# The second pair's LN1 and queries moved into the prologue, the first C before the row factors, and LN1 of later pairs one slot sooner, in a gated cross-attention and expert kernel

## The chip, the cores and the metric

One Trainium2 chip, one of its cores. The metric is the device time of one execution in microseconds (us); the kernel before took 172.43 us (median of 3 runs, 171.98 to 172.49). About 0.3% (0.5 us) is what a measurement of this kernel can tell from no change.

## What is computed

x and ctx are 8 x 256 x 128 (batch, tokens, width), 8 heads of width 16. Cut to what matters here:

```python
q = layernorm(x)                                   # LN1
ig, fg = [q, ctx, ctx] @ igate_w.T + igate_b, [q, ctx, ctx] @ fgate_w.T + fgate_b
F = cumsum(log_sigmoid(fg)); log_D = tril(F_s - F_t + ig_t)
m = max_t(log_D); D = exp(log_D - m)
C = (q @ ctx.T) / sqrt(16) * D                     # per head, causal
h = (C / (max(|sum_t C|, exp(-m)) + 1e-6)) @ ctx   # per head
x1 = x + headnorm(h) * norm_w
x2 = layernorm(x1)                                 # LN2
gate = top4(softmax(x2 @ router_w.T))              # 16 routed experts, 2 shared
out = x1 + sum_e gate_e * gelu(x2 @ up_e.T) @ down_e.T + shared experts
```

The change touches only LN1, q, and the order of the first steps up to C.

## The kernel before

**Tiles.** The 8 batches are worked on as 4 pairs (`PAIRS`) of 512 tokens, four 128-token tiles (`PTILES`) each. Attention runs in 16 units (`UNITS`): unit u is four heads of batch u // 2. After them 36 chunks of the expert part follow. Engines are programmed separately, each by one instruction stream in a fixed order, and they meet on semaphores alone. Each stream has a prologue and then a loop over slots v; pair i owns slots 4i to 4i+3 (r = v % 4).

**Steps of a pair.** `first_stats` (DVE, the mean and variance of x), `first_rstd` (ACT, Ln and Exp on four columns), `first_shift` (DVE), `first_norm` (ACT, four 128x128 activations into `xhat`), `turn_queries` (PE, four transposes of `xhat` into the PSUM bank `pS`), `take_queries` (ACT, `pS` to `qT`), `gates` (PE, 16 small products), `take_gates` (ACT, softplus in four activations), `gate_rows` (DVE: nF, Grow, the scan Mrow, the low parts of Gst and Mst, FM, negc), `high_rows` (ACT, the high parts of Gst and Mst), `row_factors` (ACT: two exponentials into `rowq`, one into `erow`), `turn_rows` (PE, these into `pS` as two products and two transposes) and `read_rows` (DVE, from `pS` into `qdec` and `tokq`). For pair 0 `first_norm` makes half of the tiles and DVE the other half.

**Steps of a unit.** `exponents` (PE, into the two banks `pE`), `decay` (ACT, D = exp of `pE`), `causal` (POOL, a mask over D), `products` (PE, queries by keys into the two banks `pQK`), `weigh` (DVE, C = pQK * D), `heads` (PE). `pE` and `pQK` hold one unit each, so `exponents(u+1)` waits for `decay(u)`, and `products(u+1)` for `weigh(u)`. Once in a batch there are `weigh_values` (DVE), `make_state` (PE) and `mask_state` (DVE).

**Order around the change.** PE's prologue: `WARM_UP` (four products over zeros), `turn_queries(0)`, `gates(0)`, `products(0)`, `WARM_GATES` more products over zeros, `exponents(0)`, `turn_rows(0)`; then slot v: `exponents(v+1)`, `make_state` where v is even, `turn_heads` where it is odd, `gates(i+1)` at r = 1, `heads(v-1)`, `products(v+1)`, `turn_queries(i+1)` at r = 0, `turn_rows(i+1)` at r = 3. ACT's slot 4i: `decay`, `take_heads(v-1)`, `first_norm(i+1)`, `take_queries(i+1)`. DVE's prologue ends with `gate_rows(0)`, `first_stats(1)`, `read_rows(0)`, `weigh_values(0)`, and slot 0 begins with `weigh(0)`. SP issues the loads: `load_pair(i)` (x, the transposed ctx, ctx), then `load_keys(i)` (eight copies into the zeroed `keys`). POOL's prologue: zeroing, `values(0)`, `causal(0)`, `values(1)`.

Of the kernel before, what the change touches and what calls it, by code (L numbers as in the profile page):

```python
# [17 lines left out]
P = 128  # L18
BATCH, SEQ, DIM = 8, 256, 128
HEADS, HD = 8, 16  # L20
# [39 lines left out]
def build(nc, x, ctx_rows, ctx_cols, consts, up_w, down_w, out):  # L60
    with ExitStack() as stack:
# [259 lines left out]

        WARM_UP, WARM_GATES, HOLD = 4, 1, 2
        PIECES = 3
# [15 lines left out]
        def gates_psum(i):  # L339
            return pH[1][:, 2 * P:4 * P] if i == 0 else pS[:, 0:2 * P]  # L340

        def up_bank(n):
            if n % 3 == 2:
                return pH[1][:, :]
            k = 2 * (n % 3)
            return pE[:, k:k + 2, :, :].rearrange("p h k s -> p (h k s)")
# [8 lines left out]
        def _(sp):  # L355
# [3 lines left out]

            def load_pair(i):  # L360
                t = slice(i * PTILES, (i + 1) * PTILES)
                sp.dma_start(x_sb[:, t, :], xr[i]).then_inc(x_loaded[i], 16)
                sp.dma_start(ctxT[:, i * PTOK:(i + 1) * PTOK],
                             ctx_cols[:, i * PTOK:(i + 1) * PTOK]).then_inc(ctxT_loaded[i], 16)
                sp.dma_start(ctx_sb[:, t, :], cr[i]).then_inc(ctx_loaded[i], 16)
# [8 lines left out]

            load_pair(0)
            load_keys(0)
            load_pair(1)
            load_keys(1)
            sp.dma_start(up_sb[:, :], up_w).then_inc(weights_loaded, 16)
            sp.dma_start(down_sb[:, :, :], down_w).then_inc(weights_loaded, 16)  # L380
            for i in range(2, PAIRS):
                load_pair(i)
                load_keys(i)
# [34 lines left out]
        def _(pool):  # L418
            def values(i):

                t = slice(i * PTILES, (i + 1) * PTILES)
                pool.wait_ge(ctx_loaded[i], 16)
                if i >= 2:
                    pool.wait_ge(hT_in_psum, 4 * (i - 1))
                nc.gpsimd.tensor_copy(vx[:, i % 2, :, :, 0:HD],
                                      ctx_sb[:, t, :].rearrange("p t (h d) -> p t h d", d=HD)).then_inc(vx_ready, 1)

            def causal(u):
# [68 lines left out]
            nc.gpsimd.memset(keys[:, :, PTOK:], 0.0).then_inc(keys_zeroed, 1)  # L497
            values(0)
            causal(0)
            values(1)  # L500
# [28 lines left out]
        def _(act_e):  # L529
# [9 lines left out]
            def first_norm(i):  # L539

                act_e.wait_ge(ln1_shift, i + 1)
                if i:
# [40 lines left out]

            def row_factors(i):

                act_e.wait_ge(gate_steps, GATE_STEPS * i + NEGC_STEP)
                if i:
                    act_e.wait_ge(rows_in_psum, i)
                nc.scalar.activation(rowq[0:SPAN, 0:P], Grow[:, 0:P], ACT.Exp, bias=negc[:, :])
                nc.scalar.activation(rowq[ROW_LO:BOTH, :], FM[:, :], ACT.Exp, scale=-1.0)  # L590
                nc.scalar.activation(erow[:, :], Mrow[:, P:SEQ], ACT.Exp, scale=-1.0,
                                     bias=Mrow[:, P - 1:P]).then_inc(row_exps, 1)
# [117 lines left out]
            take_queries(0)  # L710
            take_gates(0)
            high_rows(0)
            row_factors(0)
            decay(0)
            first_rstd(1)
            for v in range(SLOTS):
# [17 lines left out]
                if 1 <= v < UNITS:  # L734
                    take_heads(v - 1)
                if r == 0 and i + 1 < PAIRS:
                    first_norm(i + 1)
                    take_queries(i + 1)
                if r == 2 and i + 1 < PAIRS:
                    high_rows(i + 1)  # L740
                    row_factors(i + 1)
                if v < UNITS and v in TAKE_X2:
# [39 lines left out]
        def _(pe):  # L782


            def turn_queries(i):
                pe.wait_ge(xhat_ready, i + 1)
                if i == 0:
                    pe.wait_ge(xhat_half, 1)
                if i:
                    pe.wait_ge(rows_read, i)  # L790
# [23 lines left out]
            def turn_rows(i):  # L814


                pe.wait_ge(row_exps, i + 1)
                if i == 0:
                    pe.wait_ge(rows_loaded, 16 * 6)
                if i == 3:  # L820
                    pe.wait_ge(x2T_ready, 1)
                for bb in range(2):
                    nc.tensor.matmul(pS[:, bb * P:(bb + 1) * P], spread[:, bb * P:(bb + 1) * P],
                                     erow[:, :], start=True, stop=True)
                for k in range(TILES):
                    last = nc.tensor.transpose(pS[:, 256 + P * k:256 + P * k + BOTH],
                                               rowq[:, k * P:(k + 1) * P], ident[0:BOTH, 0:BOTH])
                last.then_inc(rows_in_psum, 1)
# [73 lines left out]
            def turn_heads(u):  # L902
                b, q = divmod(u, 2)
                pe.wait_ge(hT_ready, u + 1)
                if q == 0 and b:
                    pe.wait_ge(norm_steps, NORM_STEPS * (b - 1) + N_SCALED)
# [132 lines left out]
            for _ in range(WARM_GATES):  # L1039
                nc.tensor.matmul(up_bank(0), zeros[:, 0:P], zeros, start=True, stop=True)  # L1040
            exponents(0)
            turn_rows(0)

            def router_products(v):
# [8 lines left out]
            for v in range(SLOTS):  # L1053
                i, r = divmod(v, 4)
                if v + 1 < UNITS:
                    exponents(v + 1)
                if v % 2 == 0 and v < UNITS:
                    make_state(v // 2)
                if v % 2 == 1 and 3 <= v < UNITS:
                    turn_heads(v - 3)  # L1060
# [5 lines left out]
                if 1 <= v <= UNITS:  # L1066
                    heads(v - 1)
                if v + 1 < UNITS:
                    products(v + 1)
                if r == 0 and i + 1 < PAIRS:  # L1070
                    turn_queries(i + 1)
                if r == 3 and i + 1 < PAIRS:
# [31 lines left out]
        def _(dve):  # L1104
# [47 lines left out]
            def read_rows(i):  # L1152
                dve.wait_ge(rows_in_psum, i + 1)
                if i >= 2:
                    dve.wait_ge(hT_in_psum, 4 * (i - 1))
                nc.vector.tensor_tensor(qdec[:, i % 2, :, :], pS[:, 0:2 * P].rearrange("p (b s) -> p b s", b=2),
                                        qT[:, i % 2, :].rearrange("p (b s) -> p b s", b=2)[:, :, P:SEQ], ALU.mult)
                nc.vector.tensor_copy(tokq[:, i % 2, :, :, :],
                                      pS[:, 256:512].rearrange("p (k x v) -> p k x v", k=TILES, x=4)[:, :, :, 0:HEADS]
                                      ).then_inc(rows_read, 1)  # L1160
# [192 lines left out]
            nc.vector.tensor_copy(sel[:, :, :], selrow[:, :, :].rearrange("p b h -> p (b h)").unsqueeze(2).to_broadcast([P, ROWS, P]))  # L1353
            nc.vector.tensor_copy(esel[:, :, :], const("selcol").unsqueeze(2).to_broadcast([P, EXPERTS, HID]))
            dve.wait_ge(pool_consts, 1)
            gate_rows(0)
            first_stats(1)
            read_rows(0)
            weigh_values(0)
            for v in range(SLOTS):  # L1360
# [7 lines left out]
                if v == UNITS:  # L1368
# [6 lines left out]
                    head_variance(LAST)  # L1375
                if v < UNITS:
                    weigh(v)
                if 0 < n < NCHUNK and n % CHUNKS < CHUNKS - 1:
                    weigh_experts(n)
                if r == 0 and i + 1 < PAIRS:  # L1380
                    first_shift(i + 1)
                for j in range(LATE, PAIRS):
# [95 lines left out]
```

## Time and profile before

| | us |
|---|---|
| median of 3 runs (lowest, highest) | 172.43 (171.98, 172.49) |
| the profiled execution, its own time | 170.94 |
| its span, first to last instruction | 169.20 |
| outside the span (170.94 - 169.20) | 1.74 |
| PE busy, 89% of the span | 150.1 |
| DVE busy, 67% | 113.9 |
| ACT busy, 65% | 110.0 |
| POOL busy, 59% | 99.4 |

The page gives the span in 40 slices of 4.23 us. The attention units run from about 15 to 101 us, and the expert part from there on. A "granted clock" of 1.00 is TensorE at 2.4 GHz, one of 0.50 at 1.2 GHz.

Durations of the steps, read in the timeline (first start to last end; where PE has two, the first is at a granted clock of 0.50, the second at 1.00):

| step | us |
|---|---|
| PE exponents | 2.07 / 1.20 |
| PE turn_rows | 1.76 / 1.04 |
| PE make_state | 1.02 / 0.59 |
| PE turn_queries, products | 0.66, 1.16 |
| PE gates, heads | 1.07, 1.20 |
| ACT decay, erow, take_queries | 1.02, 0.40, 0.60 |
| ACT first_norm of four tiles | 1.63 |
| ACT first_rstd (both) | 0.52 |
| DVE first_stats (both) | 1.27 |
| DVE weigh | 1.21 |
| DVE read_rows, weigh_values | 0.63, 0.43 |
| DVE mask_state, first_shift | 0.42, 0.15 |
| POOL causal | 1.09 |

### The profile page before, as it was taken

How to read it: one execution, taken by the hardware profiler on the slowest of the kernel's cores; microseconds unless marked ns; L12 is line 12 of the kernel's file. 1: busy time of each engine (PE TensorE's matmuls, PEld its weight loads, DVE VectorE, ACT ScalarE, POOL GpSimd, SP SyncE). 2: the span in 40 equal slices, each digit the busy share in tenths (PEclk: the TensorE clock that was granted, in tenths of full speed). 3: DMA queues.
4: the chain of work that ended last, by engine and by line, in shares of the span. 5: the costliest groups of instructions: out<-in, count | busy, mean ns of one | idle time of the engine just before them, and what ended most of it. 6: DMA issues, size and time to landing. Idle time of an engine off the chain costs nothing.

```text
span 169.2 us, 3460 instructions
## 1 busy us (share of the span) xinstructions
PE 150.1 (89%) x1141; PEld 108.6 (64%) x1141; DVE 113.9 (67%) x335; ACT 110.0 (65%) x232; POOL 99.4 (59%) x102
## 2 busy tenths in 40 slices
PE   6994989897998879979999979969978999999991
PEld 2344867674776667759586547637847888887840
DVE  1559573989599997997799998643359434643611
ACT  3354478456776559957548467559698877777801
POOL 8600362222380824929979478749784797987910
PEclk9997599999999999998799999999999999999998
DMA  5979970000000000000000000000000894996102
GB/s 161 266 206 323 267 187 4 0 0 6 4 0 0 0 4 0 4 2 0 4 2 0 6 0 0 2 0 0 4 0 8 200 229 79 231 231 159 48 14 62
DMA packets 10864, 11.47 MB, mean 68 GB/s; under 512 B 1200, under 2 KB 7360, under 8 KB 10848
## 3 DMA queue, kind: packets, MB, share of 16 engines
q1 hardware_dynamic: 10608, 10.69, 24.8%
q10 hardware_dynamic: 240, 0.57, 1.1%
q8 instruction: 9, 0.15, 0.4%
q14 instruction: 7, 0.06, 0.1%
HBM read 10.14 MB, written 1.11 MB: 67 GB/s over the span
## 4 chain that ended last, share of the span: by engine, by line
PE 50%; DVE 20%; issue 11%; POOL 8%; ACT 7%; DMA 3%; DVEq 0%; ACTq 0%; POOLq 0%
PE pQK L863 3%; PE pE L840 3%; DMA x_sb<-x 3%; PE pE L844 3%; POOL D L432 3%; PE pE L977 2%; ACT xhat L546 2%; PE pE L978 2%; PE pE L979 2%; PE pT L1005 2%; DVE C L1179 2%; DVE Mrow L1138 2%; PE pT L1007 2%; PE pT L1006 2%; PE pH L1005 2%
## 5 line engine op out<-in xcount | busy, mean ns | idle before, releaser
L432 POOL TENSOR_SCALAR_AFFINE_SELECT D<-D 128x1024 f32<-128x1024 f32 x16 | 18.1, 1132 | 39.8 <-ACT D L598 39.8
L1179 DVE TENSOR_TENSOR C<-pQK,D 128x1024 f32<-128x1024 f32 x16 | 19.4, 1210 | 4.9 <-PE pQK L863 4.2
L685 ACT ACTIVATE sel<-spares 128x512 fp32r<-128x512 f32 x29 | 18.2, 626 | 4.3 <-PE pH L1007 2.4
L598 ACT ACTIVATE D<-pE 128x1024 f32<-128x1024 f32 x16 | 16.3, 1016 | 5.3 <-PE pE L844 5.2
L1316 DVE TENSOR_TENSOR spares<-pQK,spares 128x512 f32<-128x512 f32 x16 | 10.9, 683 | 11.9 <-PE pQK L960 6.7
L863 PE MATMUL pQK<-qT,keys 32*128 32x128 f32 x256 | 18.6, 282 | 0.1
L863 PEld LDWEIGHTS pQK<-qT,keys 32*128 32x128 f32 x256 | 15.6, 186 | 4.1 <-issue 4.1
L840 PE MATMUL pE<-sel,Gst 128*128 128x256 f32 x64 | 12.6, 323 | 4.7 <-DVE Gst L1142 4.7
L487 POOL TENSOR_TENSOR Mst<-spares,sel 128x512 fp32r<-128x512 f32 x10 | 13.0, 1300 | 5.6 <-ACT sel L685 5.6
L487 POOL TENSOR_TENSOR Gst<-spares,sel 128x512 fp32r<-128x512 f32 x10 | 12.9, 1293 | 3.0 <-ACT sel L685 2.8
L840 PEld LDWEIGHTS pE<-sel,Gst 128*128 128x128 f32 x64 | 9.4, 206 | 6.8 <-DVE Gst L1142 6.2
L487 POOL TENSOR_TENSOR sel<-spares,sel 128x512 fp32r<-128x512 f32 x9 | 11.6, 1292 | 0.4 <-ACT sel L685 0.3
L605 ACT ACTIVATE hT<-pH 128x256 f32<-128x256 f32 x16 | 6.1, 379 | 8.8 <-PE pH L898 8.7
L844 PE MATMUL pE<-Mst,sel 128*128 128x256 f32 x64 | 11.4, 306 | 0.0
L977 PE MATMUL pE<-x2hi,up_hi 128*128 128x512 f32 x24 | 10.7, 444 | 0.0
L629 ACT ACTIVATE x2hat<-x_sb,shift,rstd 128x128 f32<-128x128 f32 x16 | 6.8, 485 | 4.8 <-DVE shift L1247 4.8
L844 PEld LDWEIGHTS pE<-Mst,sel 128*128 128x128 f32 x64 | 9.7, 211 | 0.0
L1316 DVE TENSOR_TENSOR spares<-pQK,keys 128x512 f32<-128x512 f32 x8 | 5.5, 690 | 6.0 <-ACT pQK L675 6.0
L978 PE MATMUL pE<-x2lo,up_hi 128*128 128x512 f32 x24 | 9.5, 395 | 0.0
L979 PE MATMUL pE<-x2hi,up_lo 128*128 128x512 f32 x24 | 9.5, 394 | 0.0
L895 PE MATMUL pH<-qdec,state 128*128 128x128 f32 x32 | 8.1, 337 | 0.0
L1032 PE MATMUL pE<-D 128*128 128x512 f32 x8 | 6.8, 1029 | 1.5 <-DVE D L1331 1.5
(194 smaller groups left out, 397.9 us busy)
## 6 DMA issues: line engine op xcount, KB each, us to landing
keys<-gate_rows_hbm SPq DMA_DIRECT2D x8, 256.0 KB, 5.6
x_sb<-x SPq DMA_DIRECT2D x4, 256.0 KB, 4.6
ctxT<-ctx_cols SPq DMA_DIRECT2D x4, 256.0 KB, 5.3
ctx_sb<-ctx_rows SPq DMA_DIRECT2D x4, 256.0 KB, 5.7
keys<-ctx_cols SPq DMA_DIRECT2D x32, 32.0 KB, 3.7
D<-gate_rows_hbm SPq DMA_DIRECT2D x4, 256.0 KB, 4.7
C<-gate_rows_hbm SPq DMA_DIRECT2D x4, 256.0 KB, 6.9
out<-spares SPq DMA_DIRECT2D x3, 256.0 KB, 6.1
```

What stands on the lines that cost most here:

```text
L432: nc.gpsimd.affine_select(out=d, in_=d, pattern=[[0, UHEADS * TILES], [1, P]], compare_op=ALU.is_ge, fill=0.0, base=0, channel_multiplier= ...
L487: nc.gpsimd.tensor_tensor(gact_lo[n % 3], gact[n % 4], gact_hi[n % 3].bitcast(F32), ALU.subtract).then_inc(gact_lo_ready, 1)
L598: nc.scalar.activation(D[:, u % 2, :, :, :].rearrange("p h k s -> p (h k s)"), pE[:, :, :, :].rearrange("p h k s -> p (h k s)"), ACT.Exp). ...
L685: nc.scalar.activation(gact_hi[n % 3], gact[n % 4], ACT.Copy).then_inc(gact_hi_ready, 1)
L840: nc.tensor.matmul(pE[:, 2 * half:2 * half + 2, k, :], Gst[:, i % 2, k * P:(k + 1) * P], sel[:, r:r + 2, :], start=(k == 0), stop=False, s ...
L844: last = nc.tensor.matmul(pE[:, j, :, :], sel[:, bb * HEADS + q * UHEADS + j, :], Mst[:, i % 2, :], start=False, stop=True, skip_group_che ...
L863: last = nc.tensor.matmul(pQK[:, 2 * group + e, k, :], keys[rows, e, a + k * P:a + (k + 1) * P], qT[rows, i % 2, t:t + P], start=True, sto ...
L977: nc.tensor.matmul(up_bank(n), up_hi[:, w], x2hi[:, t], start=True, stop=False)
L978: nc.tensor.matmul(up_bank(n), up_hi[:, w], x2lo[:, t], start=False, stop=False)
L979: nc.tensor.matmul(up_bank(n), up_lo[:, w], x2hi[:, t], start=False, stop=True).then_inc(up_in_psum, 1)
L1179: nc.vector.tensor_tensor(C[:, u % 2, :, :, :].rearrange(flat), pQK[:, :, :, :].rearrange(flat), D[:, u % 2, :, :, :].rearrange(flat), ALU ...
L1316: nc.vector.tensor_tensor(gact[n % 4], spread_bank(n), other, ALU.mult).then_inc(gact_ready, 1)
```

## The change

- ACT's `row_factors` is cut in two. Its prologue becomes `first_norm(0)`, `take_queries(0)`, `take_gates(0)`, `first_rstd(1)`, `high_rows(0)`, `token_factors(0)`, `decay(0)`, `query_factors`, `take_queries(1)`.
- The `xhat` of pair 1 is made by POOL (`second_pair_norm`, four instructions of 128x128) between `values(0)` and `causal(0)`, without a `first_shift`.
- PE: `WARM_GATES` goes from 1 to 3; behind `exponents(0)` come `turn_queries(1)`, `exponents(1)`, `turn_rows(0)` (its target for pair 0 is now the bank `pT`) and `products(1)`. For pairs 2 and 3 `turn_queries` stands in slot 4i ahead of `heads` and `products`.
- DVE: `first_stats(1)` ahead of `gate_rows(0)`, `weigh(0)` ahead of `read_rows(0)`, `first_shift(i+2)` at r = 2 just ahead of `gate_rows(i+1)`.
- ACT: `first_norm(i+2)` at r = 3.
- SP: x of pair 1 is loaded ahead of the keys of pair 0, and the ctx of pair 1 behind them.

```diff
-        WARM_UP, WARM_GATES, HOLD = 4, 1, 2
+        WARM_UP, WARM_GATES, HOLD = 4, 3, 2
+        def rows_psum(i):
+            return pT if i == 0 else pS
...
-            load_pair(0)
+            load_x(0)
+            load_ctx(0)
+            load_x(1)
             load_keys(0)
-            load_pair(1)
+            load_ctx(1)
...
+            def second_pair_norm():
+                pool.wait_ge(ln1_rstd, 2)
+                pool.wait_ge(qT_in_psum, 1)
+                for k in range(PTILES):
+                    last = nc.gpsimd.tensor_scalar(xhat[:, k, :], x_sb[:, PTILES + k, :], mv1[:, 1, k, 0:1],
+                                                   rstd1[:, 1, k:k + 1], ALU.subtract, ALU.mult)
+                last.then_inc(xhat_ready, 1)
             values(0)
+            second_pair_norm()
             causal(0)
...
             take_gates(0)
+            first_rstd(1)
             high_rows(0)
-            row_factors(0)
+            token_factors(0)
             decay(0)
-            first_rstd(1)
+            query_factors()
+            take_queries(1)
...
-                if r == 0 and i + 1 < PAIRS:
-                    first_norm(i + 1)
+                if r == 0 and 1 <= i and i + 1 < PAIRS:
                     take_queries(i + 1)
+                if r == 3 and i + 2 < PAIRS:
+                    first_norm(i + 2)
...
-                if i:
+                if i >= 2:
                     pe.wait_ge(rows_read, i)
             exponents(0)
+            turn_queries(1)
+            exponents(1)
             turn_rows(0)
+            products(1)
...
-                if v + 1 < UNITS:
+                if 1 <= v and v + 1 < UNITS:
                     exponents(v + 1)
                 if v % 2 == 0 and v < UNITS:
                     make_state(v // 2)
+                if r == 0 and 1 <= i and i + 1 < PAIRS:
+                    turn_queries(i + 1)
...
-                if v + 1 < UNITS:
+                if 1 <= v and v + 1 < UNITS:
                     products(v + 1)
-                if r == 0 and i + 1 < PAIRS:
-                    turn_queries(i + 1)
...
+            first_stats(1)
             gate_rows(0)
-            first_stats(1)
+            weigh(0)
             read_rows(0)
...
-                if v < UNITS:
+                if 1 <= v < UNITS:
                     weigh(v)
-                if r == 0 and i + 1 < PAIRS:
-                    first_shift(i + 1)
+                if r == 2 and i + 2 < PAIRS:
+                    first_shift(i + 2)
```

## Rows read from the trace of the kernel before

**Rows 1.** The page: granted clock of PE in 40 slices.

```profile
PEclk9997599999999999998799999999999999999998
```

**Rows 2.** The chain that ended last, in order of time: start, us, what.

```profile
17.24 1.22 PE pS L823 x4
...
20.80 0.90 issue
21.70 1.64 ACT xhat L546 x4
...
40.66 1.64 ACT xhat L546 x4
```

**Rows 3.** Waits of the span: who waited for whom, us in total, times, longest.

```profile
PE pE L840 <- DVE Gst L1142: 4.7, 4, 2.2
...
PE pS L792 <- ACT xhat L546: 2.9, 4, 0.9
```

**Rows 4.** Timeline: start, us, engine, line, operation, idle before; later transposes of queries.

```profile
42.34 0.66 PE L792 MATMUL pS<-cst,xhat 128*128 128x128 f32 x4 [0.94 <-ACT xhat L546]
```

**Rows 5.** Timeline of the prologue: idle time of DVE, ACT, POOL, and stats of pair 1.

```profile
12.51 0.68 DVE L1130 TENSOR_TENSOR_SCAN nF<-below,soft 40x256 f32<-40x256 f32 x1 [1.57 <-ACT soft L571]
...
13.73 0.42 ACT L580 ACTIVATE Gst<-Grow 40x256 fp32r<-40x256 f32 x1 [1.33 <-DVE Grow L1135]
...
15.84 0.85 DVE L1108 BATCH_NORM_STATS2 st<-x_sb 128x6 f32<-128x128 f32 x4
...
18.31 1.10 POOL L432 TENSOR_SCALAR_AFFINE_SELECT D<-D 128x1024 f32<-128x1024 f32 x1 [9.60 <-ACT D L598]
```

**Rows 6.** Timeline: ACT's factors, first decay, first C, products of unit 2.

```profile
15.95 0.40 ACT L589 ACTIVATE rowq<-Grow,negc 40x128 f32<-40x128 f32 x1 [1.07 <-DVE negc L1150]
...
17.21 1.02 ACT L598 ACTIVATE D<-pE 128x1024 f32<-128x1024 f32 x1
...
20.17 1.21 DVE L1179 TENSOR_TENSOR C<-pQK,D 128x1024 f32<-128x1024 f32 x1
...
26.91 1.16 PE L863 MATMUL pQK<-qT,keys 32*128 32x128 f32 x16
```

**Rows 7.** Windows: stretch, length, PE busy, PEld, DVE, ACT, POOL, granted clock, DMA share, GB/s.

```profile
12.70:14.90 2.20, 0.00 (x0) 0.00 (x0) 2.07 (x4) 0.83 (x2) 0.00 (x0) 0.92 0.95 272
14.90:17.00 2.10, 2.07 (x8) 1.78 (x8) 1.96 (x11) 1.03 (x3) 0.00 (x0) 0.50 1.02 376
```

**Rows 8.** Timeline of PE: warm gate, exponents at either clock, row turns.

```profile
11.55 1.12 PE L1040 MATMUL pE<-D 128*128 128x512 f32 x2
...
14.92 1.22 PE L840 MATMUL pE<-sel,Gst 128*128 128x256 f32 x4 [2.25 <-DVE Gst L1142]
...
23.80 0.72 PE L840 MATMUL pE<-sel,Gst 128*128 128x256 f32 x4
...
24.36 0.63 PE L844 MATMUL pE<-Mst,sel 128*128 128x256 f32 x4
...
36.34 0.71 PE L823 MATMUL pS<-erow,spread 40*128 40x128 f32 x4
```

**Rows 9.** Timeline: a scan of DVE beside a select of POOL.

```profile
30.35 1.09 POOL L432 TENSOR_SCALAR_AFFINE_SELECT D<-D 128x1024 f32<-128x1024 f32 x1 [3.14 <-ACT D L598]
...
30.48 1.50 DVE L1138 TENSOR_TENSOR_SCAN Mrow<-Grow 40x256 f32<-40x256 f32 x1
```

**Rows 10.** The four scans of that line: duration in ns, min/median/max.

```profile
L1138 DVE TENSOR_TENSOR_SCAN Mrow<-Grow x4: 683/1280/1498, 13.7 to 70.7; 40x256 f32<-40x256 f32 x4
```

**Rows 11.** Groups of POOL's instructions by form: busy us, mean ns.

```profile
L487 POOL TENSOR_TENSOR Mst<-spares,sel 128x512 fp32r<-128x512 f32 x10 | 13.0, 1300 | 5.6 <-ACT sel L685 5.6
...
L425 POOL COPY vx<-ctx_sb 128x512 f32<-128x512 f32 x4 | 2.9, 734 | 1.5 <-DMA ctx_sb<-ctx_rows 1.5
...
L467 POOL TENSOR_SCALAR logvar<-mv 128x4 f32<-128x4 f32 x2 | 0.5, 228 | 4.4 <-DVE mv L1236 4.4
```

**Rows 12.** Timeline of ACT in slot 3: the square of the heads.

```profile
37.12 0.42 ACT L609 ACTIVATE hsq<-hc 128x256 f32<-128x256 f32 x1 [1.20 <-DVE hc L1219]
```

More of the change, by code:

```diff
@@ L358, in _, with load_x, load_ctx @@
             orr = out.rearrange("(i k p) d -> i p k d", k=PTILES, p=P)
-            def load_pair(i):
+            def load_x(i):
+                sp.dma_start(x_sb[:, i * PTILES:(i + 1) * PTILES, :], xr[i]).then_inc(x_loaded[i], 16)
+            def load_ctx(i):
                 t = slice(i * PTILES, (i + 1) * PTILES)
-                sp.dma_start(x_sb[:, t, :], xr[i]).then_inc(x_loaded[i], 16)
                 sp.dma_start(ctxT[:, i * PTOK:(i + 1) * PTOK],
@@ L381, in _ @@
             for i in range(2, PAIRS):
-                load_pair(i)
+                load_x(i)
+                load_ctx(i)
                 load_keys(i)
@@ L539, in first_norm @@
             def first_norm(i):
-                act_e.wait_ge(ln1_shift, i + 1)
+                act_e.wait_ge(ln1_shift, max(i, 1))
                 if i:
@@ L582, in high_rows, with token_factors @@
                 nc.scalar.activation(Mst[0:SPAN, i % 2, :], Mrow[:, :], ACT.Copy, scale=-1.0).then_inc(split_hi, 1)
-            def row_factors(i):
+            def token_factors(i):
                 act_e.wait_ge(gate_steps, GATE_STEPS * i + NEGC_STEP)
@@ L590, in row_factors, with query_factors @@
                 nc.scalar.activation(rowq[ROW_LO:BOTH, :], FM[:, :], ACT.Exp, scale=-1.0)
+            def query_factors():
                 nc.scalar.activation(erow[:, :], Mrow[:, P:SEQ], ACT.Exp, scale=-1.0,
@@ L735, in _ @@
                     take_heads(v - 1)
-                if r == 0 and i + 1 < PAIRS:
-                    first_norm(i + 1)
+                if r == 0 and 1 <= i and i + 1 < PAIRS:
                     take_queries(i + 1)
+                if r == 3 and i + 2 < PAIRS:
+                    first_norm(i + 2)
                 if r == 2 and i + 1 < PAIRS:
                     high_rows(i + 1)
-                    row_factors(i + 1)
+                    token_factors(i + 1)
+                    query_factors()
                 if v < UNITS and v in TAKE_X2:
@@ L821, in turn_rows @@
                     pe.wait_ge(x2T_ready, 1)
+                bank = rows_psum(i)
                 for bb in range(2):
-                    nc.tensor.matmul(pS[:, bb * P:(bb + 1) * P], spread[:, bb * P:(bb + 1) * P],
+                    nc.tensor.matmul(bank[:, bb * P:(bb + 1) * P], spread[:, bb * P:(bb + 1) * P],
                                      erow[:, :], start=True, stop=True)
                 for k in range(TILES):
-                    last = nc.tensor.transpose(pS[:, 256 + P * k:256 + P * k + BOTH],
+                    last = nc.tensor.transpose(bank[:, 256 + P * k:256 + P * k + BOTH],
                                                rowq[:, k * P:(k + 1) * P], ident[0:BOTH, 0:BOTH])
@@ L904, in turn_heads @@
                 pe.wait_ge(hT_ready, u + 1)
+                if b == 0:
+                    pe.wait_ge(rows_read, 1)
                 if q == 0 and b:
@@ L1155, in read_rows @@
                     dve.wait_ge(hT_in_psum, 4 * (i - 1))
-                nc.vector.tensor_tensor(qdec[:, i % 2, :, :], pS[:, 0:2 * P].rearrange("p (b s) -> p b s", b=2),
+                bank = rows_psum(i)
+                nc.vector.tensor_tensor(qdec[:, i % 2, :, :], bank[:, 0:2 * P].rearrange("p (b s) -> p b s", b=2),
                                         qT[:, i % 2, :].rearrange("p (b s) -> p b s", b=2)[:, :, P:SEQ], ALU.mult)
                 nc.vector.tensor_copy(tokq[:, i % 2, :, :, :],
-                                      pS[:, 256:512].rearrange("p (k x v) -> p k x v", k=TILES, x=4)[:, :, :, 0:HEADS]
+                                      bank[:, 256:512].rearrange("p (k x v) -> p k x v", k=TILES, x=4)[:, :, :, 0:HEADS]
                                       ).then_inc(rows_read, 1)
```

## The prediction

> **What bounds the kernel now.** I read the views in this order: the page's row of granted clocks, the chain of waits, the sum of the waits, the timeline of the first 45 us, then windows, and prices by form. Ahead of the first unit the chain walks once through LN1, gates and rows of pair 0, and every link depends on the one before; from 17 us on it is mostly PE. Three things stand out. First, PE works its first steps at half speed: the page's clock falls to 0.7 and 0.5 in slices 4 and 5 [rows 1], and the windows put it in place, 0.92 granted while PE does nothing from 12.70 to 14.90 us, 0.50 behind that [rows 7]. Second, the row factors stand on the path ahead of the second unit (turn_rows, 1.22 us of it in one link at 17.24), and 3.4 us later the chain goes through ACT's four `xhat` of pair 1, from 21.70 to 23.34, with PE waiting [rows 2]. Third, the same 1.64 us link is back at 40.66 for pair 2 [rows 2], and PE's transposes wait 0.94 us for it [rows 4]; pair 3 repeats that with the same 0.94 at 62.41. Over all four pairs these waits are 2.9 us on PE [rows 3]. Between these places PE has next to no gaps, so what leaves its queue there moves all that follows, the expert part included, which starts when the last unit is through.
>
> **The prologue, step by step.** The new work has cover. DVE sat idle 1.57 us before nF [rows 5]; `first_stats(1)` costs 1.27 (the table of steps; 0.85 of it is the first four [rows 5]) and fits in. `first_rstd(1)` (0.52 us in the table) fits into ACT's 1.33 us before Gst [rows 5]. Without these gaps each would cost its length on the gate chain. POOL was idle for 9.60 us before the first `causal` [rows 5]; its four instructions can start when the reciprocal deviations are there, 12.95. No row shows such an instruction of 128 columns: from below, POOL's scalar operation on 4 columns, 228 ns; from above its product of two tiles of 512 columns, 1300 ns; nearest is the copy of 512 columns with 734 ns [rows 11], and between 228 and 734 a quarter of the columns gives some 0.35 us. Four are 1.4 us (bounds 0.9 to 5.2), done by about 15.
>
> What they may cost is DVE's time. A scan of Mrow that began 0.13 us behind a select of POOL took 1.50 us instead of 0.68; it ended 0.54 us after the select [rows 9], while the undisturbed one had 683 ns [rows 10]. The Trainium skill (SBUF — State Buffer, "Who interferes with whom") says that a DVE instruction with two inputs in SBUF waits out a POOL instruction that reads SBUF, whichever began first being served whole; the scan and the select fit that. So in the gate chain the scan Mrow, the low part of Gst, that of Mst and FM may each wait for a POOL instruction. I take 0.2 us in all (bounds 0, and four times the length of one: 1.4 at my price). Gst, written out at 14.87 so far, is ready at 15.1.
>
> The two added warm gates: one gate (its two halves) took 1.12 us from 11.55 [rows 8], and two more at its stride of about 0.5 us a half add some 2 us, in which PE did nothing [rows 7]. They end at about 14.4, before Gst is ready, so the cost is nothing; without the gap, 2 us. I expect the granted clock to stay 1.00, since PE is then idle for 0.7 us, and in the trace it kept 1.00 over idle times of 0.94 [rows 4]. What follows then runs at the warm rates: exponents 0.72 and 0.63 us overlapped, 1.2 in all, instead of 1.22 and 2.07 in all; turn_rows 0.71 for its first half and 1.04 in all, instead of 1.22 and 1.76 [rows 2, 8].
>
> The timetable, from the durations of the table of steps:
>
> - PE exponents(0) 15.1 to 16.3, turn_queries(1) to 17.0.
> - ACT: negc comes 0.2 later, so the two `rowq` (2 x 0.40, from 15.95 before [rows 6]) are done at 17.0 and D(0) runs 17.0 to 18.0 (before 17.21 to 18.23). Taking erow off it gives only 0.2 here, as the exponents came at 17.0 before as well.
> - POOL causal(0) to 19.2; DVE C(0) 19.25 to 20.45, where before it began at 20.17 [rows 6].
> - PE exponents(1) 18.05 to 19.25 (before they ended at 20.74), ACT erow and qT meanwhile, D(1) 19.3 to 20.3. PE turn_rows(0) 19.25 to 20.3. It is 1.3 us later than before (19.0): that is what the new order costs, and it is late next.
> - PE products(1) 20.5 to 21.65. DVE reads rows and weighs values, 0.63 + 0.43 us, from 20.5; POOL's causal(1) runs until 21.4 and may hold up the second, so 21.7.
> - PE make_state(0) 21.8 to 22.4, exponents(2) to 23.6, gates(1) to 24.65, heads(0) to 25.8. DVE mask_state 22.5 to 22.9, first_stats(2) to 24.2, C(1) to 25.45, which leaves 0.35 us of cover for products(2).
> - products(2) starts at 25.8, where it started at 26.91 [rows 6]: **1.1 us** gained. Bounds: a POOL price or a wait may take 1.4 of it back; were C(1) early and the rows not late, 1.5.
>
> **DMAs.** x of pair 1 goes out on SP's queue as the fourth load, 4 us sooner, and each of the eight loads of keys(0) goes one issue (about 0.45 us) later; so do all eight behind it by no more. In slices 1 and 2 the core moved 161 and 266 GB/s, so 256 KB ahead of the keys make them about 1 us late. Only products(0) waits for them; it would end by 12.7 rather than 11.6, and warm gates and idle time stand behind it. The ctx of pair 1 leaves 4 us later and is read behind 19 us. I cost all of this at 0 (at most 0.5).
>
> **Slots 4 and 8.** `first_norm(i+2)` goes to ACT's slot 3 and 7. In slot 3 it stands ahead of the square of the heads, before which ACT was idle for 1.20 us [rows 12]: with take_heads done at 35.93 it ends at 37.6, the square at 38.0 instead of 37.54, and decay(5) had begun at 38.37. So there it is covered; in slot 7 the same sum ends at 57.84 with decay(9) at 57.91, covered by 0.07. On PE the transposes come ahead of heads(3) and find `xhat` ready: the 0.94 us of wait go [rows 4]. take_queries ends 1.0 us after heads, before gates(2) is due. `exponents(6)` follows products(5) at once. Gain **0.94** in slot 4 and **0.94** in slot 8; bounds 0.4 (if C(5), which waits for products(5) now, becomes the bound) and 1.0 each. With `take_queries` behind `take_heads` nothing else is behind this wait on ACT but decay(6), due 1.2 us later.
>
> `first_shift(2)` and `first_shift(3)` now stand right in front of gate_rows on DVE, for whose Gst PE waits: 0.15 us each, partly hidden as the scan behind it waits for POOL's select anyway [rows 9]. I take **0.1** each (0 to 0.6).
>
> **Sum.** 1.1 + 0.94 + 0.94 - 0.2 = 2.8 us. Against the profiled execution (span 169.2, its own time 170.94 with 1.74 around it) that gives 166.4 and 168.1. The median of the runs shown is 172.43, 1.5 above that execution; I take the difference off it: **169.6 us**.
>
> **Rivals.**
>
> - The clock falls all the same (12%). For: with one gate PE had 1.1 us of work before 14.9 and the clock fell, and in the new order it has another gap of 1.1 us before exponents(1). Against: the waits of 0.94 did it nothing. Exponents at 2.07 twice and turn_rows at 1.76 end at about 22.1, and exponents(2) starts near 24.2 instead of 23.80: the prologue loses 0.3 and the sum is 1.3, so 171.1.
> - The slots' gains don't come through (10%): DVE and POOL hold the path at each gate_rows (rows 9 shows them in each other's way). PE waits 4.7 us for Gst over the four pairs [rows 3], 2.2 of it in the prologue. Only the prologue's 1.1 less 0.2 is left, 171.5.
> - Slower (8%). One mechanism: POOL's four norms lie in gate_rows(0), and by the locking of [rows 9] each of the four DVE instructions with two SBUF inputs waits for one of them, 4p in series on the path. It decides from 4p = 2.8, p = 0.7 us, what a copy of four times the columns costs; at the 1300 ns of [rows 11] it is 5.2 us, so 172.43 + 5.2 - 2.8 = 174.8; with p = 0.9, 173.2. For: such a form isn't in the trace, and a two-input one costs nearly twice the copy. Against: its price is by columns, and there are 128.
> - It does nothing (4%): what is saved in front is waited for behind, 172.4.
> - Better (8%): slices 19 and 20 have 0.8 and 0.7 of the clock [rows 1], that is some 3.4 us at half speed with PE on the path; if the shift takes that away, up to 1.7 us more, 168.0.
>
> **How the numbers follow.** The forecast has 58%, its own range 168.7 to 170.6. 168.3 to 171.6 leaves out the slower case, no change, and half of the better one and of the tail of the second, under 2 in 10. Faster by over 0.3% (below 171.9): 58 + 12 + 10 + 8, less 3 for spreads, 0.85. Within 0.3%: 0.06. Slower: 0.09.
>
> **What would show it.** Right: granted clock 1.00 from 14.5 to 18 us; POOL's four instructions between 13 and 15.5 with some 0.35 us each; exponents(1) done near 19.3 and turn_rows(0) near 20.3; products(2) near 25.8; no wait of the transposes on `xhat` at slots 4 and 8. Wrong: a POOL instruction above 0.7 us, a stretched Mrow or Gst, DVE's C(1) after heads(0), decay(9) late behind `first_norm(3)`, or a new stretch of 0.50.

## The result and the profile after

The changed kernel took 166.91 us (median of 4 runs, 166.84 to 166.95), the kernel before on the same chips 172.46 (4 runs, 171.98 to 174.59). The ratio is 0.9703, 95% interval 0.9645 to 0.9761: faster, by twice what was forecast (169.6, range 168.3 to 171.6). Beside the experiments the kernel before ran 57 more times (23, 17 and 17), anywhere between 170.5 and 174.6; the ratios leave out single runs over 1.5% above the quickest, the medians below hold all.

The page of the changed kernel, its span and granted clocks, answers to [rows 1]:

```profile
span 165.2 us, 3468 instructions
...
PEclk9999999999999999999999999999999999999999
```

The clock no longer falls, neither in slices 4 and 5 nor in 19 and 20. The profiled execution took 166.88 (span 165.2), 4.0 us less in span than the 169.2 of before.

The timeline of the changed kernel in the prologue (start, us, engine, line, operation, idle before and who ended it) answers to [rows 5, 6 and 8]:

```profile
9.83 0.15 DVE L1381 TENSOR_SCALAR ngbias<-gbias 128x1 f32<-128x1 f32 x1 [1.21 <-DMA spread<-consts]
...
11.05 1.16 PE L889 MATMUL pQK<-qT,keys 32*128 32x128 f32 x16 [0.49 <-DMA keys<-ctx_cols]
...
13.04 0.65 DVE L1161 TENSOR_TENSOR_SCAN nF<-below,soft 40x256 f32<-40x256 f32 x1
...
13.80 3.54 POOL L441 TENSOR_SCALAR xhat<-x_sb,mv,rstd 128x128 f32<-128x128 f32 x4 [5.47 <-ACT rstd L555]
...
14.23 0.68 DVE L1169 TENSOR_TENSOR_SCAN Mrow<-Grow 40x256 f32<-40x256 f32 x1
...
14.95 0.50 DVE L1173 TENSOR_TENSOR Gst<-Grow,Gst 40x256 fp32r<-40x256 f32 x1
...
15.93 0.56 DVE L1180 TENSOR_TENSOR FM<-Mrow,nF 40x256 f32<-40x256 f32 x1
...
17.39 0.66 PE L817 MATMUL pS<-cst,xhat 128*128 128x128 f32 x4 [0.69 <-POOL xhat L441]
...
18.60 0.71 PE L866 MATMUL pE<-sel,Gst 128*128 128x256 f32 x4 [0.55 <-ACT D L619]
...
25.93 1.16 PE L889 MATMUL pQK<-qT,keys 32*128 32x128 f32 x16
```

The last line is products(2), at 26.91 before [rows 6]: 0.98 us sooner, with 1.1 forecast. Above it are three things that the forecast had otherwise. DVE waits 1.21 us for a small load and starts nF 0.53 later than in [rows 5]; products(0) waits 0.49 for its keys; and POOL's four norms take 3.54 us, not 1.4. The last of them ends the wait of PE's transposes (0.69), which costs nothing, because exponents(1) waits for decay(0) behind it anyway.

The same timeline in slot 4 answers to [rows 4 and 12]:

```profile
36.35 0.41 ACT L630 ACTIVATE hsq<-hc 128x256 f32<-128x256 f32 x1
...
37.38 1.02 ACT L619 ACTIVATE D<-pE 128x1024 f32<-128x1024 f32 x1 [0.62 <-PE pE L870]
...
38.01 0.60 PE L817 MATMUL pS<-cst,xhat 128*128 128x128 f32 x4
...
40.76 0.73 PE L866 MATMUL pE<-sel,Gst 128*128 128x256 f32 x4
```

The transposes wait for nothing, and ACT still waits for PE before decay(5), so the moved `first_norm` is covered.

From the starts of each unit's exponents and products in both timelines, the lead of the changed kernel grows like this (us):

| up to | before | after | lead | gained here |
|---|---|---|---|---|
| products(2) | 26.91 | 25.93 | 0.98 | 0.98, prologue |
| exponents(6) | 42.75 | 40.76 | 1.99 | 1.01, slot 4 |
| exponents(10) | 62.82 | 59.87 | 2.95 | 0.96, slot 8 |
| exponents(12) | 73.24 | 69.42 | 3.82 | 0.87, gate_rows(3) |
| exponents(14) | 84.02 | 78.87 | 5.15 | 1.33, no fall of the clock at 79.5 |
| make_state(7) | 89.33 | 85.59 | 3.74 | -1.41, given back |
| end of the span | 169.2 | 165.2 | 4.0 | 0.3 |

The row of the give-back, in the timeline of the changed kernel:

```profile
85.59 0.70 PE L899 MATMUL pH<-vw,ctx_sb 128*128 128x256 f32 x2 [1.29 <-DVE vw L1202]
```

and in that of the kernel before, where PE had hardly anything left to wait for:

```profile
89.33 0.70 PE L873 MATMUL pH<-vw,ctx_sb 128*128 128x256 f32 x2 [0.30 <-DVE vw L1170]
```

DVE's weighing of the values ends the wait in both. What PE gained by the faster clock at 79.5 it lost waiting for DVE: 0.99 us more here, and 0.35 before products(14), which did not wait in the kernel before.

### The profile page after: what moved, and what is told of

The parts are those of the page before. It is cut to its first block, busy times and chain, and to the rows that moved or that the text cites. A ratio compares the mean times of both kernels' runs of the same rounds, so it can differ in the third digit from the quotient of the medians.

```text
span 165.2 us, 3468 instructions
## 1 busy us (share of the span) xinstructions
PE 146.9 (89%) x1145; PEld 106.6 (65%) x1145; DVE 112.1 (68%) x334; ACT 108.2 (65%) x228; POOL 103.0 (62%) x106
## 4 chain that ended last, share of the span: by engine, by line
PE 48%; DVE 24%; POOL 8%; issue 7%; ACT 5%; DMA 4%; ACTq 1%; DVEq 0%; POOLq 0%
PE pQK L889 4%; DMA spread<-consts 4%; DVE C L1211 3%; PE pE L1005 3%; PE pE L1006 2%; PE pE L866 2%; PE pE L1007 2%; PE pT L1033 2%; PE pT L1035 2%; PE pT L1034 2%; PE pH L1033 2%; DVE Mrow L1169 2%; DVE vw L1202 2%; PE pH L1035 2%; PE pH L1034 2%
## 5 line engine op out<-in xcount | busy, mean ns | idle before, releaser
L889 PE MATMUL pQK<-qT,keys 32*128 32x128 f32 x256 | 18.6, 282 | 1.3 <-DVE C L1211 0.7
L866 PE MATMUL pE<-sel,Gst 128*128 128x256 f32 x64 | 11.8, 306 | 2.7 <-DVE Gst L1173 2.1
L866 PEld LDWEIGHTS pE<-sel,Gst 128*128 128x128 f32 x64 | 8.6, 188 | 5.2 <-DVE Gst L1173 3.6
L870 PE MATMUL pE<-Mst,sel 128*128 128x256 f32 x64 | 10.3, 282 | 0.0
L870 PEld LDWEIGHTS pE<-Mst,sel 128*128 128x128 f32 x64 | 8.7, 188 | 0.0
L493 POOL TENSOR_TENSOR x2lo<-x2T,x2hi 128x512 fp32r<-128x512 f32 x4 | 5.1, 1276 | 4.8 <-ACT x2hi L662 4.8
```

The lines of the kernel that those rows point to most:

```text
L866: nc.tensor.matmul(pE[:, 2 * half:2 * half + 2, k, :], Gst[:, i % 2, k * P:(k + 1) * P], sel[:, r:r + 2, :], start=(k == 0), stop=False, s ...
L870: last = nc.tensor.matmul(pE[:, j, :, :], sel[:, bb * HEADS + q * UHEADS + j, :], Mst[:, i % 2, :], start=False, stop=True, skip_group_che ...
L889: last = nc.tensor.matmul(pQK[:, 2 * group + e, k, :], keys[rows, e, a + k * P:a + (k + 1) * P], qT[rows, i % 2, t:t + P], start=True, sto ...
```

## The experiments

Two questions were left: 4.0 us of lead between two profiles where 2.8 were forecast, and 5.5 between the medians, which the forecast had at 2.8 too. The theories: **clock**, that the timed executions of before lose more to TensorE's clock than the profiled one, and **order**, that the queues alone give more than was summed.

**Three warm gates alone.**

```diff
-        WARM_UP, WARM_GATES, HOLD = 4, 1, 2
+        WARM_UP, WARM_GATES, HOLD = 4, 3, 2
```

> The kernel before with three warm gates instead of one, nothing else. Theory clock: the part of the gain that the forecast lacked (5.5 us measured against 2.8) is the clock, which the two added gates keep at 1.00 over the prologue. Exponents(0), turn_rows(0) and exponents(1) then run at the warm rates, C(0) begins at 19.5 instead of 20.17, the shift behind it at 20.7 instead of 21.31, and the xhat of pair 1 comes some 0.8 us sooner; the timed runs gain more than that, 2 to 2.5 us, as runs of the kernel before that were not the profiled one lost more to the clock. Theory order: the clock is worth no more than the 0.8 us of the path, profiled and timed: ratio 0.995, and what was missing comes from the order of the steps. Third: the gates do nothing, ratio 1.000, as ACT's factors hold the path.

Measured: 173.26 (12 runs, 171.21 to 174.22), before 173.11; ratio 1.005 (1.0006 to 1.0094). No gain at all, against all but the third expectation. Exponents(2) came 0.44 us sooner (23.36 against 23.80), and products(2) as much (26.47 against 26.91), so part of the changed kernel's 0.98 there can be had from the gates alone. The clock fell at 17.9 us instead of 14.5, behind a wait of 1.05 us for the row factors. The windows of its profile (stretch, length, PE busy, PEld, DVE, ACT, POOL, granted clock, DMA share, GB/s) show another fall, which the profiled execution of before did not have:

```profile
60.00:62.20 2.20, 1.26 (x18) 1.07 (x19) 2.17 (x11) 1.91 (x5) 0.00 (x0) 1.00 0.00 0
62.40:65.60 3.20, 3.20 (x19) 2.73 (x20) 0.45 (x3) 2.72 (x7) 0.00 (x0) 0.50 0.00 0
```

PE was busy for 1.26 of 2.20 us around its wait for the `xhat` of pair 3, and then worked a full 3.2 us at 0.50. In the profile of before the same stretch (60.21 to 62.41, PE busy for the same 1.26 of 2.20 us) left the clock at 1.00. So the wait alone does not decide whether it falls; what else does, no run here shows.

**One warm gate in the changed kernel.**

```diff
-        WARM_UP, WARM_GATES, HOLD = 4, 3, 2
+        WARM_UP, WARM_GATES, HOLD = 4, 1, 2
```

> The changed kernel with one warm gate again. Theory clock: PE is idle from about 13.3 to 15.5, the clock falls, and exponents(0), turn_queries(1), exponents(1) and turn_rows(0) run at 0.50: products(2) starts 1.5 us later than in the changed kernel (27.4 against 25.93) and the timed runs lose 2 to 2.5 us, ratio to the kernel before 0.98 to 0.985. Theory order: 1.0 us at most, ratio 0.975.

Measured: 170.06 (8 runs): three at 166.7 to 167.1, granted clock 0.99 on average, and five at 170.0 to 171.1 with 0.955 to 0.96. Windows of its profile, the columns as above:

```profile
13.40:15.40 2.00, 0.00 (x0) 0.00 (x0) 1.87 (x5) 1.03 (x3) 1.70 (x2) 1.00 0.91 265
16.40:26.60 10.20, 9.50 (x45) 7.75 (x45) 3.43 (x10) 3.63 (x6) 5.34 (x6) 0.50 0.85 225
```

PE idles 2 us, the clock falls at 16.4, when it is at work again, and stays at 0.50 for 10.2 us, although PE is busy for 9.5 of them. Products(2) starts at 28.87, 2.9 us late. So the gates don't move the lowest time (166.72 without, 166.84 with them), but with them none of the four executions of the changed kernel had this fall, and the median is 3.1 us lower. They make it rarer and don't rule it out: a variant with all three gates fell in the prologue too (under **The loads**).

**The later pairs alone**, in the kernel before:

```diff
-                if r == 0 and i + 1 < PAIRS:
-                    first_norm(i + 1)
+                if v == 0:
+                    first_norm(1)
+                    take_queries(1)
+                if r == 0 and 1 <= i and i + 1 < PAIRS:
                     take_queries(i + 1)
+                if r == 3 and i + 2 < PAIRS:
+                    first_norm(i + 2)
```

(the transposes and the shift likewise).

> The kernel before with only the later pairs changed: their LN1 at r = 3, their shift at r = 2, their transposes ahead of heads in slots 4 and 8; prologue and slot 0 as before. By the forecast's sum 0.94 + 0.94 - 0.2 = 1.7 us less, ratio 0.990, and the same profiled and timed. Theory meeting: the earlier slots also move POOL's work against gate_rows(3), so that the wait of PE before exponents(12) falls from 1.25 to about 0.4, 2.7 us less in all, ratio 0.984. Rival: without the prologue nothing of it carries, 1.000.

Measured: 167.99 (6 runs, 167.75 to 169.81), ratio 0.9803 (0.9739 to 0.9867), before 173.11. This is the larger part: 5.1 us of the median, 3.4 by the ratio. At one mean clock, 0.966, it took 168.05 where the kernel before took 170.92 to 171.05, 2.9 us less. Its own profile (169.60, mean clock 0.955) has a fall of 10.2 us in the prologue, so the time between the profiles, 1.3 us, does not show its gain. Exponents(12) comes 4.90 us after exponents(11), which was 5.78 before.

**The new prologue alone**, the later pairs as before (the reverse edit in the changed kernel):

> The changed kernel with the later pairs as before (LN1, shift and transposes of pairs 2 and 3 at r = 0), the new prologue kept. By the trace of the changed kernel products(2) starts 1.0 us sooner than before and that carries to the end: ratio 0.994. Theory clock: 1.0 profiled, and 2.5 in the timed runs, ratio 0.985 to 0.987. If the parts add up, this one's gain and that of the later pairs alone give 5.5 us.

Measured: 172.41 (12 runs, 169.34 to 174.27), ratio 0.9865 (0.981 to 0.9921). The two medians add up to 5.1 + 0.7 = 5.8 us, near the 5.5 that the expectation named. Its runs with a mean clock of 1.00 took 169.3 to 169.5, those at 0.957 took 174.1 to 174.3. In the profiled one (170.90) a fall is where it was in the first experiment, behind the wait of slot 8, and another at 78 us. Windows, the same columns:

```profile
58.00:61.30 3.30, 2.35 (x36) 1.63 (x35) 3.27 (x13) 1.92 (x5) 0.96 (x1) 0.99 0.00 0
61.40:64.60 3.20, 3.20 (x16) 3.13 (x16) 0.54 (x1) 2.13 (x7) 0.00 (x0) 0.50 0.00 0
```

The wait for `xhat` in this stretch was 0.95 us. The one of 0.94 in slot 4 of the same execution left the clock at 1.00, as did those of [rows 4].

**The waits filled, no step moved**, in the kernel before:

```diff
+                if i:
+                    pe.wait_ge(rows_read, i)
+                    nc.tensor.matmul(pS[:, :], ident, ctxT[:, 0:PTOK], start=True, stop=True)
                 pe.wait_ge(xhat_ready, i + 1)
...
-                if i:
-                    pe.wait_ge(rows_read, i)
```

> The kernel before, and in it one product of 512 columns over old data into the bank of the transposes, just before PE waits for the xhat of pairs 1, 2 and 3: its result is overwritten by them. It fills the wait (0.70, 0.94 and 0.94 us) and moves no step. Theory clock behind the wait: in many executions of the kernel before the granted clock falls after the wait of slot 8 (it did at 62 us in the run with three gates and in the one with the prologue alone), which the profiled execution of before did not show; filled, these stretches go: median from 173.1 to 171.2, and the slowest runs (174.5) to 172.5. Theory path: the gain of the later pairs is only their place in the queues, so the filled kernel is as slow as before, ratio 1.000 to 1.002 (the product is 0.2 us too long in slot 0).

Measured: 172.99 (12 runs, 170.80 to 173.59), before 173.05 (up to 174.56); ratio 0.9976 (0.9923 to 1.0029). The median did not move, against the clock theory. The spread did, a little: five of the twelve were at 171.3 or less (one of the 17 of before) and none above 173.6 (four of before). The page of the profiled one (173.59) shows where the clock fell instead:

```profile
PEclk9999558999999999999699999999999999999999
```

It stayed at 1.00 behind the filled waits of slots 4 and 8 and fell at 81 us, as before at 79.5. But it was at 0.50 for 10.2 us in the prologue (6.8 in the profile of before), and exponents(2) began at 26.04 instead of 23.80.

**The same and three warm gates:**

> The kernel before with the same three filling products and with three warm gates. If the clock in prologue and slots is what makes the kernel before vary from 170.9 to 174.5, this one keeps within 1 us, with a median of 170.3 to 170.8 (0.4 for the prologue at the fast clock). What is then left to the changed kernel, 3.5 to 4 us, is the order of the steps. If it still spreads over 3 us, the clock falls at other places too.

Measured: 170.94 (6 runs: four at 170.5 to 171.1, two at 173.2), ratio 0.9855 (0.9796 to 0.9914). Neither addition moved the median alone; together they take 2.1 us off it with every step in its old place. From here to the changed kernel it is 170.94 - 166.91 = 4.0 us, which leaves about 1.5 of the 5.5 to the clock. The 4.0 are not order alone: that they equal the lead between the two profiles is no proof, as the profile of this run (171.08) still has two falls, at 18.6 and 73.3 us. Six runs in two groups also make its median uncertain.

**The prologue alone with filled waits** (the filling product for pairs 2 and 3):

> The kernel with the new prologue alone, with filling products in PE's waits of slots 4 and 8. Unfilled it spread from 169.3 to 174.3, with falls of the clock at 61 and 78 us in its profile. Theory clock behind the wait: filled, all runs lie within 169.3 to 170.7, and the median falls from 172.4 to 169.6 though no step moved; the changed kernel then differs by the order of the later pairs alone, 2.7 us. Rival: the clock falls for another reason (the router's small products), and the spread stays.

Measured: 171.28 (12 runs: five at 169.6 to 169.8, three near 171.3, three at 172.8, one at 175.4). The median is 1.1 lower than unfilled, but that of the kernel before beside it was 0.8 lower as well (172.32 against 173.11), so the filling is not shown to have moved it. The spread stays: the clock also falls at places that these fillings don't touch. Which ones, and whether the router's products have to do with it, as the rival has it, stays open. Its profiled execution had no fall (0.998), so it can be laid beside the changed kernel: span 168.0 against 165.2. At one clock the order of the later pairs is worth 2.8 us, where the forecast had 0.94 + 0.94 - 0.2 = 1.7. The other 1.2 of the 4.0 (169.2 - 168.0) come with the new prologue, and are order and clock together, as the profile of before had a mean clock of 0.967. This trace also bears out the last rows of the table: at full clock from exponents(12) to exponents(14) it took 9.41 us (10.78 before, 9.45 in the changed kernel), and PE then waited 1.27 before make_state(7), as long as in the changed kernel.

**The 0.87 us at gate_rows(3).** In the kernel before, ACT began decay(10) 2.07 us after exponents(10) began, as `qT`, four small functions and a weight copy stood in front; after the change it is 1.24. This experiment puts the delay back into the changed kernel:

```diff
+                if v == 9:
+                    nc.scalar.activation(spares[:, 0:720], ctxT[:, 0:720], ACT.Copy)
                 if v + 1 < UNITS:
                     decay(v + 1)
```

> The changed kernel with one useless copy of 720 columns (about 0.8 us) on ACT just before decay(10), so that decay(10) comes as long behind exponents(10) as in the kernel before (2.07 us instead of 1.24). Theory meeting: that delay alone makes POOL's causal(10), finish, values(3) and causal(11) fall on DVE's gate_rows(3) again, and the distance from exponents(11) to exponents(12) grows from 4.9 back to 5.8 us (before: 5.78): some 0.9 us at exponents(12) and 0.5 to 0.9 in the time, 167.4 to 167.8. Rival: ACT's delay is absorbed and the 0.9 us come from elsewhere: 4.9 us stay, 166.9.

Measured: 168.16 (4 runs, 167.28 to 170.07); the profiled one 167.36, all at a clock of 1.00, against 166.88. In its timeline:

```profile
60.92 0.79 ACT L751 ACTIVATE spares<-ctxT 128x720 f32<-128x720 f32 x1
...
67.38 1.37 DVE L1171 TENSOR_TENSOR_SCAN Mrow<-Grow 40x256 f32<-40x256 f32 x1
...
68.16 1.48 POOL L449 TENSOR_SCALAR_AFFINE_SELECT D<-D 128x1024 f32<-128x1024 f32 x1
...
68.90 1.01 DVE L1175 TENSOR_TENSOR Gst<-Grow,Gst 40x256 fp32r<-40x256 f32 x1
...
69.97 0.73 PE L868 MATMUL pE<-sel,Gst 128*128 128x256 f32 x4 [0.97 <-DVE Gst L1175]
```

and in that of the changed kernel:

```profile
67.38 0.80 DVE L1169 TENSOR_TENSOR_SCAN Mrow<-Grow 40x256 f32<-40x256 f32 x1
67.59 1.47 POOL L449 TENSOR_SCALAR_AFFINE_SELECT D<-D 128x1024 f32<-128x1024 f32 x1
...
68.94 0.42 DVE L1173 TENSOR_TENSOR Gst<-Grow,Gst 40x256 fp32r<-40x256 f32 x1 [0.77 <-ACT Gst L598]
...
69.42 0.74 PE L866 MATMUL pE<-sel,Gst 128*128 128x256 f32 x4 [0.37 <-DVE Gst L1173]
```

With the delay the low part of Gst starts into POOL's select and takes 1.01 instead of 0.42, as it took 1.13 before, and PE waits 0.97 instead of 0.37. From exponents(11) to exponents(12) it is 5.49 us against 4.89, so 0.60 of the 0.87 are back. The copy brought decay(10) to 1.80 us behind exponents(10), not quite to 2.07. So at least 0.60 of the 0.87 at exponents(12) is this meeting, brought about by ACT's queue; the rest is not settled.

**The loads.**

```diff
-            load_x(1)
             load_keys(0)
+            load_x(1)
```

> The changed kernel with x of pair 1 loaded behind the keys of pair 0, as before. In the changed kernel DVE waits 1.21 us for the small loads of the row constants and starts nF at 13.04 instead of 12.51, and products(0) waits 0.49 us for keys. If the x load in front is the cause, nF comes at 12.5 again, and the kernel gains 0.5 us (166.4); if the small loads are late by chance, nothing changes (166.9), or first_stats(1) now waits for x and loses up to 0.5.

Measured: 166.44 (6 runs, 166.19 to 169.17), 0.47 less than the changed kernel, about as much as a measurement can tell. DVE's wait falls and nF starts 0.72 sooner; its timeline:

```profile
9.07 0.16 DVE L1381 TENSOR_SCALAR ngbias<-gbias 128x1 f32<-128x1 f32 x1 [0.97 <-DMA spread<-consts]
...
12.32 0.68 DVE L1161 TENSOR_TENSOR_SCAN nF<-below,soft 40x256 f32<-40x256 f32 x1
```

The other traces agree: `ngbias`, which waits for the small loads, starts at 9.56 to 9.88 in all seven with this x load in front, and at 8.84 to 9.21 in all seven with it behind. The profiled execution itself was the slowest of the six (169.17), and its page shows why:

```profile
PEclk9999957999999999999999999999999999999999
```

The clock fell at 20.7 us and stayed down for 6.8, in spite of three warm gates. So products(2) started at 28.19 in this trace, and that none of the changed kernel's four executions lost time to such a fall is in part luck.

**The cast of esel behind gate_rows(0)**, which takes 0.69 us out of DVE's queue ahead of nF.

```diff
-            nc.vector.tensor_copy(esel[:, :, :], const("selcol")...)
...
             gate_rows(0)
+            nc.vector.tensor_copy(esel[:, :, :], const("selcol")...)
             weigh(0)
```

> The changed kernel with DVE's cast of esel (0.69 us, first read at 97 us) moved from before first_stats(1) to behind gate_rows(0), where DVE waits 3.2 us for the first mask. nF starts 0.6 us sooner and the gate chain with it; POOL's four norms start 0.6 sooner too. By the path this is 0.5 us less at the end (166.4); if the clock or the meeting of DVE and POOL decides, it is lost: 166.9.

Measured: 166.39 (6 runs, 166.19 to 167.75), ratio 0.9621 (0.9564 to 0.9677). It beats both kernels: 6.1 us below the 172.46 of before, and 0.5 below the changed one, which the profiles bear out (span 164.5 against 165.2, both at a clock of 1.00). Its nF began at 12.42 and its exponents(1) at 18.01, 0.62 and 0.59 sooner.

**The first decay ahead of the row factors, and all three together.**

```diff
-            token_factors(0)
             decay(0)
+            token_factors(0)
             query_factors()
```

> The changed kernel with the cast of esel behind gate_rows(0) and ACT's first decay ahead of both row factors. Decay(0) no longer waits 0.8 us for the two of them and starts at the end of exponents(0), 16.1 instead of 16.9; mask, C(0) and exponents(1) follow 0.7 sooner, but turn_rows(0) now stands behind exponents(1) and the three factors, which end at 18.4. Theory: 0.4 to 0.6 us less than with esel alone (166.39), so 165.9. Rival: POOL's four norms (0.885 us each) end at 16.8, and transposes and the mask behind them take the place: 166.3.

Measured: 166.56 (4 runs, 166.34 to 167.91). Decay(0) began at 16.23, but POOL's norms ended at 17.6 and PE's transposes, in front of exponents(1), waited 1.43 us for them; exponents(1) began at 18.03, as with the esel move alone (18.01). The rival was right about the place. It had the norms end at 16.8, and they came later because of the esel move itself: in the trace with that move alone the third norm took 1.79 us (14.92 to 16.71), with DVE's cast of esel under way from 15.89 to 16.56, where it took 1.06 in the changed kernel. So the norms started 0.88 sooner than there and ended 0.15 later. No run has the cast at a place where it meets no norm.

> The one before with x of pair 1 loaded behind the keys of pair 0 as well. The order of loads is worth 0.4 us alone; the esel move has taken the same slack already (nF waits for ACT at 12.4 there), so I expect 0 to 0.2 more: 165.7 to 165.9. If keys(0) in time or the small loads still count, 0.4 more.

Measured: 166.87 (4 runs, 166.69 to 167.89). Loads and esel don't add up: both remove the same delay in front of nF. It starts at 12.32 with the one, 12.42 with the other and 12.50 with both, and exponents(1) at 17.91, 18.01 and 18.04. The profile of this run (166.70) also has a fall of the clock at about 74 us, so its median is no clean measure of the order.

## Why the prediction was wrong

The direction and the places of the forecast were right; the size was half, for two reasons. Between the profiles it was 4.0 where the sum had 2.8, and between the medians 1.5 us more, which point to the clock.

**The step that failed most** is the last of the sum: "The median of the runs shown is 172.43, 1.5 above that execution; I take the difference off it." The 1.5 us were carried over as if they belonged to the measurement. The runs point to the clock: the profiled execution of before (170.94) lies at the low end of 170.5 to 174.6, and the changed kernel's median (166.91) lies on its own profiled execution (166.88). Of the 57 executions of before, the five with a mean clock of 0.966 took 170.9 to 171.1 and the eleven with 0.951 took 174.3 to 174.6; at other values it does not order them (three at 0.945 took 173.1 to 173.3). Filled waits with warm gates took 2.1 us off the median of before without moving a step. How much of the 5.5 is clock is not settled closer than this, and why one execution falls where another doesn't stays open. The rival "Better" named the clock but saw only the stretch in slices 19 and 20, gave it 8%, and priced it at up to 1.7 us; in the profiles that stretch was worth 1.33 and then nothing, as DVE took 1.41 back at make_state(7). The price was in executions that the one trace doesn't show, behind the wait of slot 8, in a longer fall in the prologue and at other places.

**The second** is the sentence on the slots, "nothing else is behind this wait on ACT but decay(6), due 1.2 us later". Each slot gave what was forecast (1.01 and 0.96 for 0.94), and that is as far as the sum went. But in slot 8 the moved `xhat` and `qT` also freed ACT's queue ahead of decay(10), and that shifted POOL's select off gate_rows(3): 0.87 us more, of which the delay experiment returned 0.60. That a select and gate_rows meet stood in [rows 9]. All that the changed order of the later pairs gave, at one clock, was 2.8 us for a forecast of 1.7.

The other steps:

- **Prologue**, 1.1 forecast, 0.98 measured, near by luck, from errors that went opposite ways. The timetable set PE's steps end to end: it has 4.0 us from make_state(0) to products(2), the trace 3.61, as each step starts before the one ahead has ended. And loads were costed at 0 and cost 0.5 us: x of pair 1 in front of the keys held up the small loads on the other queue, and DVE's selection casts stood behind these, a queue that the step never followed.
- **The POOL price**, 0.35 us each, was 0.885, between the bounds. By the slower rival that was above its point of 0.7. But the waits that it named hardly came: beside POOL's norms Mrow took its 0.68, Mst its 0.42, Gst 0.50 instead of 0.42, FM 0.56 instead of 0.42. That is 0.22 us, the 0.2 of the sum, and not one norm's length for each of the four. So the rule that the prediction cites, one instruction waiting out the other, did not show at that size here, and the measurement decides.
- **The clock in the prologue** stayed at 1.00 in the profile, as forecast, and none of the four executions lost time to a fall there, in part by luck (the loads, above); and what it is worth was underrated: with one gate the changed kernel loses 3.1 us of its median. The rival had the prologue lose 0.3 us against before; with one gate products(2) started at 28.87, 1.96 later than before.
- **The shifts ahead of gate_rows**, 0.1 each, cost nothing that can be seen: the lead is 1.00 at exponents(4), behind the first, and 1.96 at exponents(9), behind both.
- **decay(9) behind first_norm(3)** was not late; exponents(10) gained in full.

## What to carry to other kernels

Lay the profiled execution beside all timed ones before adding up: where it lies at one end of a wide spread, part of the time may be clock that the trace doesn't hold, and a change that closes short waits can be worth more than these waits. Filling a wait with a useless product, in place, helps to part the clock from the order, but only profiles without a fall can be laid side by side, as here the 168.0 and the 165.2. And when a step leaves an engine's queue, follow what stands behind it there up to its next meeting with another engine, and every small load behind the one that was moved.

## What the runs showed of the hardware

- With one warm gate in the changed kernel PE was idle for 2.0 us up to 15.4, still at a granted clock of 1.00. At 16.4 the clock fell to 0.50 and stayed there through 10.2 us of nearly unbroken work (9.5 us busy).
- It fell as well behind stretches with PE busy for 1.26 of 2.2 us (three gates alone) and 2.35 of 3.3 us (prologue alone). In the profile of before the same stretches, 1.26 of 2.2 and 2.36 of 3.3 us busy, left it at 1.00.
- A POOL subtract-and-multiply of 128x128 with both scalars per partition took 0.78 to 1.06 us in the changed kernel, more than its copy of 128x512 (0.734 in [rows 11]). The 0.78 is the one that ran when DVE had ended its gate rows; beside DVE's cast of 128x1024 one took 1.79 (esel moved).
- DVE's scan over two inputs in SBUF ran at its undisturbed 0.68 us while such a POOL instruction was under way, where beside a select of POOL the same scan took 1.50 [rows 9].
